# A fused hybrid layer on eight cores: loads of the start reordered over three queues, constant products before x, shorter routing, three raw buffers

## The chip, the cores and the metric

The kernel runs on the eight cores of one Trainium2 chip, one sequence of 128 tokens by 512 features a core, with no exchange between cores. Each core holds all the work of its sequence and reads all weights itself, about 70 MB. The metric is the device time in microseconds of the slowest core; the time of the kernel before is the median of three runs.

## The reference

Four parts follow each other on a sequence x of 128 x 512 (all in fp32 unless said):

```python
# 1 dense layer with two of eight low-rank experts
base = x @ W.T;  logits = x @ Wr.T;  logits[:, lang] += 5.0
topw, topi = top_k(logits, 2);  gates = one_hot(topi) * softmax(topw)      # summed over the two
x1 = base + 2.0 * sum_e gates[:, e] * ((x @ A[e].T) @ B[e].T)
# 2 mamba2 block: 128 heads of 64, 8 groups, state 128, kernel 4, one chunk of 128 steps
gate, hBC, dt = split(x1 @ in_proj_w.T);  hBC = silu(conv1d(hBC) + conv_b)
dt = softplus(dt + dt_bias);  L = exp(segsum(-exp(A_log) * dt))
y = ((C @ B.T) * L) @ (hs * dt) + D * hs
x2 = x + (rmsnorm_by_group(y * silu(gate)) * norm_weight) @ out_proj_w.T   # acc
# 3 dense layer with the low-rank adapter of one labeler
x3 = x2 @ W2.T + 0.5 * (x2 @ lora_A[label]) @ lora_B_w.T
# 4 rmsnorm, and a gated feed-forward whose activations and weights are rounded to int8 by row
q, s = quant(rmsnorm(x3) * w);  h = silu(q @ Wgq.T * s * wsg) * (q @ Wuq.T * s * wsu)
out = x2 + quant(h) @ Wdq.T * scales
```

The two sums with x and x2 are the kernel's: its tile acc starts as a load of x_tok and takes the groups of part 2.

## The kernel before

Each engine has a hand-written program; semaphores join them. The order within an engine, and within its DMA queue, is the order of its program.

**Start.** SyncE (lines 304 to 327) issues every load: x transposed (xT), the router's weight (crt), cond_at (cat), the language id (idi), the dense weight cond_wt in two halves by output columns (cwt, four pieces of 1 KB a partition each, lines 308 to 310), cond_bt, in_wdt, and between the 1 MB pieces of in_w (load_w, line 285) small parameters: dt_bias and a_log (hpar), conv_w and conv_b (cw, cb), D, the norm weight and the label. TensorE (936 to 956) takes the logits when x and crt have landed, then x by cond_at (lows), then 16 products of the dense weight (32 passes, an fp32 product being two) over four banks, with the transpose of the gates (949) between the third and the fourth tile; four products with cond_bt (cbt) close the sums. VectorE routes in a chain in which each step waits for the one before (649 to 679): 15 steps to the difference of the two highest logits, ScalarE's exponential (545), six steps and the spread of the gates. The result is hT.

**dt.** One product by in_wdt, softplus over ScalarE, GpSimd and VectorE (553 to 562, 412 to 427), and then three bf16 parts of -exp(A_log) dt. SyncE waits for them (329), stores them to DRAM (331), waits for the stores (334), and reads them back as rows by head (336); acc and the first piece of out_w are issued between, the further weights after it. 

**Quads.** 36 pieces of in_w are projected: four for B and C (project_conv 0 to 3), then 16 quads of 8 heads, each with a conv piece and a gate piece. project (958) is 16 products of 128 columns, 32 passes. A conv piece takes ScalarE's base (495), VectorE's twelve taps (701) and ScalarE's silu (507). project_conv(c) may start when the taps of piece c - 2 are done, as two banks alternate. spread(q) (985) takes the decay rows of the quad's heads into two banks, eight products of 128 columns with a column of pick as selector; VectorE scans them (716), ScalarE exponentiates (519), VectorE multiplies by G (724). turn_hs (1005) transposes hs, VectorE makes X (728), scan_product (1017) is 16 products. The gate multiplies (740), ScalarE applies the norm weight (526), and out_product (1041), eight products of 512 columns a quad, adds into a bank. TensorE's order over q is that of lines 1080 to 1117: transpose, conv piece of quad q + 2, spread(q + 1), scan product q, gate piece q + 1, out product q - 1, raw unit. For q = 1 the out product of quad 0 is the first product with wo (out_w).

**Raw units.** 15 units of the feed-forward's weights (11 of 512 KB, 4 of 704 KB) are rounded on the way, one a quad: SyncE loads one into one of two raw buffers (295), VectorE takes its scales (raw_scales, 760), GpSimd rounds it (round_raw 429, keep_raw 437), TensorE transposes it (turn_raw, 996), ScalarE keeps it (534). TensorE waits in turn_raw for GpSimd. Unit 0 is scaled between the taps of pieces 1 and 2 (784). GpSimd also selects the adapter (select_lora, 445), after unit 0 and before the quads. SyncE's loop over q (342 to 349) loads raw unit q + 1, two pieces of in_w and a piece of out_w; each load waits for its buffer, and all loads behind it in the queue wait too.

**End.** The last sum, the adapter layer, norm and feed-forward (1119 to 1194), which the change leaves as they are.

## Time and profile before

| | |
|---|---|
| median of three runs | 288.04 us (286.51 to 314.34) |
| profiled execution | 287.55 us |
| its spans by core, 0 to 7 | 284.8, 279.7, 280.3, 285.8, 282.3, 284.1, 284.7, 281.2 us |
| TensorE, VectorE, ScalarE, GpSimd busy on core 3 | 94, 75, 52, 28% |
| DMA on core 3 | 70.06 MB, mean 245 GB/s; 192 and 151 GB/s from 35 to 40 and 40 to 45 us, 338 and 355 GB/s in the ten us before |

The slowest core is core 3. The busy share of TensorE is an average: it waits at the start, in the stretch up to 75 us and at the end, and hardly between. The times of the sections below are those of the profiled execution, in us from the first instruction of the core that is named.

### The profile page before, as it was taken

The page shows a single profiled execution, that of the slowest core. Times are in us where ns is not written, and L with a number is a line of the kernel's source. Part 1 is how long each engine was busy: PE and PEld are TensorE (multiplying, and loading weights), DVE is VectorE, ACT ScalarE, POOL GpSimd, SP SyncE. Part 2 cuts the span into 40 slices and gives each one's busy share as a digit, 9 for nine tenths or more (in the row PEclk, how much of TensorE's full clock was granted, in tenths as well). Part 3 has the DMA queues.
Part 4 walks back from the last instruction along what each step waited for, and adds up shares of the span by engine and source line. Part 5 has one row for each costly group of instructions (what it writes and reads, how often), then busy time and mean ns, then how long its engine had stood idle before and what let it go on. Part 6 is the DMA issues. An engine that isn't in the chain of part 4 may idle for free.

```text
span 285.8 us, 5488 instructions; the slowest of 8 cores (279.7 to 285.8 us)
## 1 busy us (share of the span) xinstructions
PE 267.5 (94%) x2082; PEld 217.9 (76%) x2082; DVE 214.0 (75%) x538; ACT 147.9 (52%) x292; POOL 79.0 (28%) x122
## 2 busy tenths in 40 slices
PE   4798897995999999999999999999999999999995
PEld 4698896995797979797878878797979796745444
DVE  2437879566889959895988698699959898732584
ACT  1065448285287473737555665548383838451131
POOL 1023300364070550415050405331550322100140
PEclk9999998999999999999999999999999999999999
DMA  5899939999999999999999795988594220404201
GB/s 139 250 331 316 347 122 281 316 319 342 336 350 345 336 335 349 336 313 327 344 321 350 239 355 176 376 225 328 176 371 140 63 122 2 147 2 139 101 1 37
DMA packets 14705, 70.06 MB, mean 245 GB/s; under 512 B 3357, under 2 KB 4791, under 8 KB 7767
## 3 DMA queue, kind: packets, MB, share of 16 engines
q1 hardware_dynamic: 14679, 69.71, 72.8%
q8 instruction: 16, 0.26, 0.4%
q14 instruction: 10, 0.08, 0.1%
HBM read 69.33 MB, written 0.37 MB: 244 GB/s over the span
## 4 chain that ended last, share of the span: by engine, by line
PE 73%; DMA 14%; DVE 4%; SPq 4%; POOL 2%; issue 1%; ACT 1%; DVEq 0%; POOLq 0%
PE psG L962 18%; PE psO L1051 17%; PE psH L962 15%; DMA raw<-w_gate_up 7%; PE psY L1023 5%; DMA seg_rows<-parts 4%; DMA cwt<-cond_wt 3%; PE psS L992 3%; PE psH L1051 2%; PE psS L1002 2%; PE psT L1014 2%; PE psH L952 1%; SPq L288 1%; PE psH L1192 1%; PE psT L1029 1%
## 5 line engine op out<-in xcount | busy, mean ns | idle before, releaser
L962 PE MATMUL psH<-hT,wq 128*128 128x128 f32 x640 | 75.1, 276 | 2.4 <-DVE cv L701 2.0
L962 PEld LDWEIGHTS psH<-hT,wq 128*128 128x128 f32 x640 | 73.0, 192 | 3.0 <-DVE cv L701 2.4
L701 DVE SCALAR_TENSOR_TENSOR cv<-psH,cw,cv 128x127 f32<-128x127 f32 (+2 forms) x240 | 63.0, 336 | 4.3 <-ACT cv L495 4.3
L962 PE MATMUL psG<-hT,wq 128*128 128x128 f32 x512 | 62.9, 282 | 2.1 <-DMA wq<-in_w 2.1
L962 PEld LDWEIGHTS psG<-hT,wq 128*128 128x128 f32 x512 | 60.0, 196 | 3.7 <-DMA wq<-in_w 2.2
L495 ACT ACTIVATE cv<-psH,cb,cw 128x128 f32<-128x128 f32 x80 | 30.1, 456 | 45.8 <-PE psH L962 45.6
L1051 PE MATMUL psO<-wo,xn 128*128 128x512 f32 x112 | 50.6, 593 | 0.0
L386 POOL TENSOR_TENSOR sq<-sq 128x256 f32<-128x256 f32 x15 | 11.7, 781 | 116.5 <-ACT sq L532 116.5
L716 DVE TENSOR_TENSOR_SCAN LM<-psS,keep_gt 128x512 f32<-128x512 f32 x32 | 37.2, 1202 | 0.0
L1051 PEld LDWEIGHTS psO<-wo,xn 128*128 128x128 f32 x112 | 20.1, 190 | 19.8 <-issue 15.7
L526 ACT ACTIVATE xn<-xg,ncol 128x128 f32<-128x128 f32 x64 | 20.4, 388 | 26.3 <-DVE xg L740 26.3
L728 DVE TENSOR_TENSOR X<-psT,dts 128x512 f32<-128x512 f32 x16 | 11.0, 689 | 23.7 <-PE psT L1014 23.7
L519 ACT ACTIVATE LM<-LM 128x512 f32<-128x512 f32 x32 | 19.2, 626 | 14.8 <-DVE LM L716 14.7
L434 POOL TENSOR_SCALAR raw<-raw,finv 128x512 f32<-128x512 f32 (+1 forms) x26 | 22.6, 880 | 11.5 <-DVE finv L770 11.5
L766 DVE TENSOR_REDUCE fmax<-raw 128x2 f32<-128x1024 f32 (+1 forms) x15 | 19.8, 1320 | 7.8 <-DMA raw<-w_gate_up 7.8
L724 DVE TENSOR_TENSOR LM<-LM,G 128x512 f32<-128x512 f32 x32 | 24.0, 792 | 0.8 <-ACT LM L519 0.8
L1023 PE MATMUL psY<-LM,X 128*64 128x128 f32 x256 | 17.5, 279 | 3.0 <-DVE X L728 3.0
L734 DVE SCALAR_TENSOR_TENSOR y<-hs,dcol,psY 128x128 f32<-128x128 f32 x64 | 17.5, 333 | 1.3 <-PE psY L1023 1.3
L1023 PEld LDWEIGHTS psY<-LM,X 128*64 128x64 f32 x256 | 13.6, 136 | 5.4 <-DVE X L728 3.9
L443 POOL TENSOR_SCALAR q_raw<-raw 128x1024 bf16<-128x1024 f32 (+1 forms) x15 | 16.9, 1130 | 1.3
L507 ACT ACTIVATE hs<-cv 128x512 f32<-128x512 f32 x20 | 12.7, 634 | 6.1 <-DVE cv L701 6.0
L1002 PEld LDWEIGHTS psS<-ident_b,q_raw 128*128 128x128 bf16 x132 | 8.6, 98 | 6.9 <-issue 6.8
(212 smaller groups left out, 276.7 us busy)
## 6 DMA issues: line engine op xcount, KB each, us to landing
wq<-in_w SPq DMA_DIRECT2D x36, 1024.0 KB, 14.1
wo<-out_w SPq DMA_DIRECT2D x16, 1024.0 KB, 11.2
raw<-w_gate_up SPq DMA_DIRECT2D x11, 512.0 KB, 13.6
raw<-w_down SPq DMA_DIRECT2D x4, 704.0 KB, 6.7
gu_s<-ws_dram SPq DMA_DIRECT2D x1, 1408.0 KB, 6.1
cwt<-cond_wt SPq DMA_DIRECT2D x2, 512.0 KB, 7.7
c2wt<-cond_wt SPq DMA_DIRECT2D x1, 1024.0 KB, 4.7
lat<-lora_at SPq DMA_DIRECT2D x1, 320.0 KB, 10.6
```

What stands on the lines that cost most here:

```text
L434: last = nc.gpsimd.tensor_scalar(part, part, finv[:, u % 2, i:i + 1], ROUND, ALU.mult, ALU.add)
L495: last = A(cv[c % 2][:, i, :], psH[c % 2][:, i * P:(i + 1) * P], ACT.Identity, bias=cb[:, n:n + 1], scale=cw[:, n, PAD:PAD + 1])
L519: A(part, part, ACT.Exp).then_inc(exp_done, 1)
L526: A(xn[q % 2][:, i, :], xg[q % 2][:, i, :], ACT.Copy, scale=ncol[:, QT * q + i:QT * q + i + 1]).then_inc(xn_done, 1)
L701: V.scalar_tensor_tensor(cv[c % 2][:, i, back_:SEQ], psH[c % 2][:, i * P:i * P + SEQ - back_], cw[:, QT * c + i, k:k + 1], cv[c % 2][:, i, ...
L716: V.tensor_tensor_scan(LM[q % 2][:, half * QH // 2:(half + 1) * QH // 2, :].rearrange("p h t -> p (h t)"), psS[half][:], keep_gt[:].rearra ...
L724: V.tensor_tensor(LM[q % 2][:, heads, :], LM[q % 2][:, heads, :], G[:, heads, :], ALU.mult).then_inc(m_done, 1)
L734: V.scalar_tensor_tensor(y2[:, i, :], hs[(NBC + q) % 2][:, i, :], dcol[:, QT * q + i:QT * q + i + 1], psY[:, i * P:(i + 1) * P], ALU.mult, ...
L766: V.tensor_reduce(fmax[:, 0:n], data, AX.X, ALU.max, apply_absolute_value=True).then_inc(raw_stats, 1)
L962: last = M(ps[:, t * P:(t + 1) * P], wq[i % W_SLOTS][:, k, t * P:(t + 1) * P], hT[:, k, :], start=k == 0, stop=k == KT - 1)
L1023: last = M(psY[HP * (h % 2):HP * (h % 2 + 1), h // 2 * P:(h // 2 + 1) * P], X[q % 2][:, h, :], LM[q % 2][:, h, :], start=True, stop=True)
L1051: last = M(out_bank(q)[:], xn[q % 2][:, i, :], wo[q % WO_SLOTS][:, i, :], start=q % 2 == 0 and i == 0, stop=q % 2 == 1 and i == QT - 1)
```

## The change

- **Loads.** SyncE now issues xT, then cond_wt in two halves by k (one piece of 4 KB a partition each), cond_at, cond_bt, in_wdt, and then only large pieces: w0 to w3, raw 0, w4 to w7, raw 1, w8, wo 0, and in the loop raw q + 2, w 2q + 9 and 2q + 10, wo q + 1; acc moves to q = 1, lat and lbt to q = 3. ScalarE's queue issues crt and idi, waits for the first half of cond_wt, and issues the seven small loads. It does so ahead of its first activation.
- **Decay rows.** GpSimd issues the store (one DMA for three parts, with the head outermost in DRAM), waits for it, and issues the three loads of rows. Rows lie by quad, so spread(q) is one product of 512 columns a half in place of four of 128.
- **TensorE's start.** 18 products of constants (256 columns, bf16) before x, 6 after the logits; the 16 products of the dense weight go by halves of k, ahead of cond_at and of the gates' transpose.
- **Routing.** VectorE's max of eight gives both highest logits in one instruction; several steps are joined, and the waits are only those that the data needs. The exponential comes after step 5. The factor 2 moves to the copy of lows.
- **Raw units.** Three buffers in place of two. raw_scales(0) moves behind the taps of piece 2, select_lora to quad 6, the wait for acc to quad 3.

```diff
+WARM_START, WARM_LOAD = 18, 6
 WARM_NORM, WARM_ROUND = 12, 16
 W_SLOTS = 6
 WO_SLOTS = 4
+RAW_SLOTS = 3
...
+        warm = sb("warm", [P, 2 * P], BF16)
...
-        rows = sb("rows", [PARTS * PICK, NH // PICK, SEQ], BF16)
+        rows = sb("rows", [PARTS * PICK, QH, SEQ], BF16)
...
-        seg_rows = nc.dram_tensor("seg_rows", [PARTS, NH, SEQ], BF16).ap()
+        seg_rows = nc.dram_tensor("seg_rows", [NH, PARTS, SEQ], BF16).ap()
...
             def load_raw(u):
 
-                need(sy, raw_kept, u - 1)
-                to, at = raw[u % 2], raw_loaded[u % 2]
+                need(sy, raw_kept, u - RAW_SLOTS + 1)
+                to, at = raw[u % RAW_SLOTS], raw_loaded[u % RAW_SLOTS]
                 if u < N_GU:
                     sy.dma_start(to[:, 0:GU_UNIT * DM].rearrange("p (i d) -> p i d", i=GU_UNIT), w_gate_up[u]).then_inc(at, 16)
                 else:
                     sy.dma_start(to[:], w_down[u - N_GU]).then_inc(at, 16)
 
             sy.dma_start(xT[:], x_t).then_inc(x_loaded, 16)
-            sy.dma_start(crt[:], cond_rt).then_inc(x_loaded, 16)
+            for half in range(2):
+                rows_ = slice(half * KT // 2, (half + 1) * KT // 2)
+                sy.dma_start(cwt[:, rows_, :], cond_wt[:, rows_, :]).then_inc(cwt_loaded[half], 16)
             sy.dma_start(cat_[:], cond_at).then_inc(cat_loaded, 16)
-            sy.dma_start(idi[:], spread_of(lang_id).to_broadcast([P, 1])).then_inc(lang_loaded, 16)
-            for half in range(2):
-                cols = slice(half * DM // 2, (half + 1) * DM // 2)
-                sy.dma_start(cwt[:, :, cols], cond_wt[:, :, cols]).then_inc(cwt_loaded[half], 16)
             sy.dma_start(cbt[:], cond_bt).then_inc(cbt_loaded, 16)
             sy.dma_start(wdt[:], in_wdt).then_inc(wdt_loaded, 16)
-            sy.dma_start(hpar[:, 0:1], column_of(dt_bias)).then_inc(head_loaded, 16)
-            sy.dma_start(hpar[:, 1:2], column_of(a_log)).then_inc(head_loaded, 16)
-            load_w(0)
-            sy.dma_start(cw[:], conv_w).then_inc(conv_loaded, 16)
-            sy.dma_start(cb[:], conv_b).then_inc(conv_loaded, 16)
-            load_w(1)
-            load_w(2)
-            sy.dma_start(dcol[:], d_col).then_inc(par_loaded, 16)
-            sy.dma_start(ncol[:], norm_col).then_inc(par_loaded, 16)
-            sy.dma_start(lab_i[:], spread_of(label_id).to_broadcast([P, 1])).then_inc(par_loaded, 16)
-            load_w(3)
-            for u in range(PRE_UNITS):
-                load_raw(u)
-            for i in range(4, W_SLOTS):
+            for i in range(W_SLOTS):
                 load_w(i)
-
-            sy.wait_ge(dt_pool, DT_STEPS)
-            for r in range(PARTS):
-                sy.dma_start(seg_rows[r], parts[:, r, :]).then_inc(seg_stored, 16)
-            sy.dma_start(acc[:], x_tok).then_inc(acc_loaded, 16)
-            load_wo(0)
-            sy.wait_ge(seg_stored, 16 * PARTS)
-            for r in range(PARTS):
-                sy.dma_start(rows[PICK * r:PICK * (r + 1)], seg_rows[r].rearrange("(g j) t -> j g t", j=PICK)
-                             ).then_inc(rows_loaded, 16)
+                if i == 3:
+                    load_raw(0)
             load_w(6)
             load_w(7)
-            sy.dma_start(lat[:], lora_at).then_inc(lora_loaded, 16)
-            sy.dma_start(lbt[:], lora_bt).then_inc(lora_loaded, 16)
+            load_raw(1)
+            load_w(8)
+            load_wo(0)
             for q in range(NQ):
-                if unit_of(q) is not None:
-                    load_raw(unit_of(q))
-                for i in (2 * q + 8, 2 * q + 9):
-                    if i < NBC + 2 * NQ:
-                        load_w(i)
+                if q < N_UNITS - 2:
+                    load_raw(q + 2)
+                if 2 * q + 9 < NBC + 2 * NQ:
+                    load_w(2 * q + 9)
+                if 2 * q + 10 < NBC + 2 * NQ:
+                    load_w(2 * q + 10)
                 if q + 1 < NQ:
                     load_wo(q + 1)
+                if q == 1:
+                    sy.dma_start(acc[:], x_tok).then_inc(acc_loaded, 16)
+                if q == 3:
+                    sy.dma_start(lat[:], lora_at).then_inc(lora_loaded, 16)
+                    sy.dma_start(lbt[:], lora_bt).then_inc(lora_loaded, 16)
...
+            GP.dma_start(seg_rows, parts[:]).then_inc(seg_stored, 16)
+            pool.wait_ge(seg_stored, 16)
+            for r in range(PARTS):
+                GP.dma_start(rows[PICK * r:PICK * (r + 1)], seg_rows[:, r, :].rearrange("(j g) t -> j g t", g=QH)
+                             ).then_inc(rows_loaded, 16)
...
-            select_lora()
             for q in range(NQ):
+                if q == 6:
+                    select_lora()
...
+            spread_of = lambda a: a.rearrange("(a n) -> a n", a=1)
+            column_of = lambda a: a.rearrange("(h a) -> h a", a=1)
+            act.dma_start(crt[:], cond_rt).then_inc(crt_loaded, 16)
+            act.dma_start(idi[:], spread_of(lang_id).to_broadcast([P, 1])).then_inc(lang_loaded, 16)
+
+            act.wait_ge(cwt_loaded[0], 16)
+            act.dma_start(hpar[:, 0:1], column_of(dt_bias)).then_inc(head_loaded, 16)
+            act.dma_start(hpar[:, 1:2], column_of(a_log)).then_inc(head_loaded, 16)
+            act.dma_start(cw[:], conv_w).then_inc(conv_loaded, 16)
+            act.dma_start(cb[:], conv_b).then_inc(conv_loaded, 16)
+            act.dma_start(dcol[:], d_col).then_inc(par_loaded, 16)
+            act.dma_start(ncol[:], norm_col).then_inc(par_loaded, 16)
+            act.dma_start(lab_i[:], spread_of(label_id).to_broadcast([P, 1])).then_inc(par_loaded, 16)
+            act.wait_ge(route, 5)
+            A(st["e"][:], st["diff"][:], ACT.Exp).then_inc(route_exp, 1)
             act.wait_ge(low_done, 1)
-            A(lows[:], psS[1][:, 0:SEQ], ACT.Copy).then_inc(low_copied, 1)
-            act.wait_ge(route, 15)
-            A(st["e"][:], st["diff"][:], ACT.Exp).then_inc(route_exp, 1)
+
+            A(lows[:], psS[1][:, 0:SEQ], ACT.Copy, scale=2.0).then_inc(low_copied, 1)
...
+            V.memset(warm[:], 1.0).then_inc(warm_ready, 1)
...
-            best(rt["logit"], "max1", "key1", "one1")
-            step(V.scalar_tensor_tensor(rt["rest"][:], rt["one1"][:], -3e38, rt["logit"][:], ALU.mult, ALU.add))
-            best(rt["rest"], "max2", "key2", "one2")
-            step(V.tensor_tensor(st["diff"][:], st["max2"][:], st["max1"][:], ALU.subtract))
-            assert count[0] == 15
...
+            V.max(rt["best"][:], rt["logit"][:]).then_inc(route, 1)
+            after(4)
+            max1, max2 = rt["best"][:, 0:1], rt["best"][:, 1:2]
+            V.tensor_tensor(st["diff"][:], max2, max1, ALU.subtract).then_inc(route, 1)
+            V.scalar_tensor_tensor(rt["key1"][:], rt["logit"][:], max1, down[:], ALU.is_equal, ALU.mult).then_inc(route, 1)
+            V.scalar_tensor_tensor(rt["key2"][:], rt["logit"][:], max2, down[:], ALU.is_equal, ALU.mult).then_inc(route, 1)
+            after(6)
+            V.tensor_reduce(st["k1"][:], rt["key1"][:], AX.X, ALU.max).then_inc(route, 1)
+            after(8)
+
+            V.tensor_scalar(rt["taken"][:], rt["key1"][:], st["k1"][:], -2.0 * NE, ALU.is_equal, ALU.mult).then_inc(route, 1)
+            after(9)
+            V.tensor_tensor(rt["left"][:], rt["key2"][:], rt["taken"][:], ALU.add).then_inc(route, 1)
             dve.wait_ge(route_exp, 1)
-            step(V.tensor_scalar(st["den"][:], st["e"][:], 1.0, None, ALU.add))
-            step(V.reciprocal(st["w1"][:], st["den"][:]))
-            step(V.tensor_tensor(st["w2"][:], st["e"][:], st["w1"][:], ALU.mult))
-            step(V.tensor_scalar(rt["gate2"][:], rt["one2"][:], st["w2"][:], 2.0, ALU.mult, ALU.mult))
-            step(V.tensor_scalar(rt["gate"][:], rt["one1"][:], st["w1"][:], 2.0, ALU.mult, ALU.mult))
-            step(V.tensor_tensor(rt["gate"][:], rt["gate"][:], rt["gate2"][:], ALU.add))
+            V.tensor_scalar(st["den"][:], st["e"][:], 1.0, None, ALU.add).then_inc(route, 1)
+            after(10)
+            V.tensor_reduce(st["k2"][:], rt["left"][:], AX.X, ALU.max).then_inc(route, 1)
+            after(11)
+            V.reciprocal(st["w1"][:], st["den"][:]).then_inc(route, 1)
+            after(13)
+            V.tensor_tensor(st["w2"][:], st["e"][:], st["w1"][:], ALU.mult).then_inc(route, 1)
+            V.tensor_scalar(rt["gate1"][:], rt["key1"][:], st["k1"][:], st["w1"][:], ALU.is_equal, ALU.mult).then_inc(route, 1)
+            after(14)
+            V.tensor_scalar(rt["gate2"][:], rt["left"][:], st["k2"][:], st["w2"][:], ALU.is_equal, ALU.mult).then_inc(route, 1)
+            after(16)
+            V.tensor_tensor(rt["gate"][:], rt["gate1"][:], rt["gate2"][:], ALU.add).then_inc(route, 1)
+            after(17)
...
+                if c == 2:
...
-            dve.wait_ge(acc_loaded, 16)
...
+                if q == 3:
+                    dve.wait_ge(acc_loaded, 16)
...
-            pe.wait_ge(x_loaded, 32)
+            def keep_awake(products):
+
+                for _ in range(products):
+                    M(psO[:, 0:2 * P], warm[:, 0:P], warm[:], start=True, stop=True)
+
+            pe.wait_ge(warm_ready, 1)
+            keep_awake(WARM_START)
+            pe.wait_ge(x_loaded, 16)
+            pe.wait_ge(crt_loaded, 16)
             for k in range(KT):
                 last = M(psS[0][:, 0:NE], xT[:, k, :], crt[:, k, :], start=k == 0, stop=k == KT - 1)
             last.then_inc(logits_done, 1)
+            keep_awake(WARM_LOAD)
+            for half in range(2):
+                pe.wait_ge(cwt_loaded[half], 16)
+                for o in range(KT):
+                    for k in range(half * KT // 2, (half + 1) * KT // 2):
+                        M(psC[o][:, 0:SEQ], cwt[:, k, o * P:(o + 1) * P], xT[:, k, :], start=k == 0, stop=False)
             pe.wait_ge(cat_loaded, 16)
             for k in range(KT):
                 last = M(psS[1][:, 0:SEQ], cat_[:, k, :], xT[:, k, :], start=k == 0, stop=k == KT - 1)
             last.then_inc(low_done, 1)
-            for o in range(KT):
-                if o == KT - 1:
-
-                    pe.wait_ge(consts, 7)
-                    pe.wait_ge(gexp_done, 1)
-                    turn(psT[:, 0:SEQ], gexp[:].rearrange("p e r -> p (e r)"), ident[:]).then_inc(gt_done, 1)
-                pe.wait_ge(cwt_loaded[o * 2 // KT], 16)
-                for k in range(KT):
-                    M(psC[o][:, 0:SEQ], cwt[:, k, o * P:(o + 1) * P], xT[:, k, :], start=k == 0, stop=False)
+            pe.wait_ge(consts, 7)
+            pe.wait_ge(gexp_done, 1)
+            turn(psT[:, 0:SEQ], gexp[:].rearrange("p e r -> p (e r)"), ident[:]).then_inc(gt_done, 1)
...
-                    for n in range(QH // 2):
-                        h = QH * q + half * QH // 2 + n
-                        last = M(psS[half][:, n * P:(n + 1) * P], pick[:, h % PICK:h % PICK + 1].to_broadcast([PARTS * PICK, P]),
-                                 rows[:, h // PICK, :], start=True, stop=True)
-                    last.then_inc(seg_ready, 1)
+                    M(psS[half][:], pick[:, q:q + 1].to_broadcast([PARTS * PICK, P]),
+                      rows[:, half * QH // 2:(half + 1) * QH // 2, :], start=True, stop=True).then_inc(seg_ready, 1)
```


Left out: the declarations of semaphores, and the places where `u % 2` of the raw buffers becomes `u % RAW_SLOTS`.

## Rows read from the trace of the kernel before

**Rows 1.** The page: its first line, and TensorE's busy time.
```profile
span 285.8 us, 5488 instructions; the slowest of 8 cores (279.7 to 285.8 us)
...
PE 267.5 (94%) x2082; PEld 217.9 (76%) x2082; DVE 214.0 (75%) x538; ACT 147.9 (52%) x292; POOL 79.0 (28%) x122
```

**Rows 2.** The cores: span and mean granted TensorE clock, one of eight.
```profile
core 1: 279.7 us, clock 0.998
```

**Rows 3.** The chain of waits, core 3: start us, us, what.
```profile
25.89 12.61 DMA seg_rows<-parts
...
46.57 20.15 DMA raw<-w_gate_up
...
96.56 0.55 PE psS L992 x8
...
109.80 0.55 PE psS L992 x8
```

**Rows 4.** The timeline of the start, core 3: start us, us, engine, line, operation.
```profile
0.79 1.28 ACT L543 ACT_TABLE_LOAD   x1 [0.79 <-PEq L1247]
...
3.89 1.88 PE L938 MATMUL psS<-crt,xT 128*128 128x8 f32 x8 [3.89 <-DMA crt<-cond_rt]
...
9.44 0.20 ACT L545 ACTIVATE s_e<-s_diff 128x1 f32<-128x1 f32 x1 [1.19 <-DVE s_diff L670]
...
10.04 3.79 PE L952 MATMUL psH<-xT,cwt 128*128 128x128 f32 x16 [2.12 <-DMA cwt<-cond_wt]
...
11.06 0.23 DVE L679 COPY gexp<-r_gate 128x128 f32<-128x128 f32 x1
...
14.61 0.27 PE L949 MATMUL psT<-ident,gexp 128*128 128x128 f32 x1
...
14.72 1.06 PE L952 MATMUL psY<-xT,cwt 128*128 128x128 f32 x8
...
17.42 3.74 PE L962 MATMUL psH<-hT,wq 128*128 128x128 f32 x32
```

**Rows 5.** The same timeline, core 3: SyncE's issues of small loads, first and last of seven.
```profile
6.42 0.59 SPq L313 DMA_DIRECT2D hpar<-dt_bias  x1
...
13.14 0.43 SPq L322 DMA_DIRECT2D lab_i<-label_id  x1
```

**Rows 6.** The timeline of core 1 from its first projection on.
```profile
18.26 7.31 PE L962 MATMUL psH<-hT,wq 128*128 128x128 f32 x64
...
25.26 0.43 POOL L426 TENSOR_TENSOR parts<-t_xa,parts 128x128 bf16<-128x128 f32 x1
...
27.16 3.84 PE L962 MATMUL psH<-hT,wq 128*128 128x128 f32 x32 [1.48 <-DVE cv L701]
...
30.61 1.21 DVE L766 TENSOR_REDUCE fmax<-raw 128x2 f32<-128x1024 f32 x1
...
64.07 1.09 PE L1023 MATMUL psY<-LM,X 128*64 128x128 f32 x16 [0.73 <-DVE X L728]
...
68.77 3.60 PE L1051 MATMUL psO<-wo,xn 128*128 128x512 f32 x8
```

**Rows 7.** The timeline of core 3, the same stage.
```profile
47.26 5.47 PE L962 MATMUL psG<-hT,wq 128*128 128x128 f32 x32 [2.08 <-DMA wq<-in_w]
...
70.21 1.09 PE L1023 MATMUL psY<-LM,X 128*64 128x128 f32 x16 [2.98 <-DVE X L728]
...
74.91 3.60 PE L1051 MATMUL psO<-wo,xn 128*128 128x512 f32 x8
```

**Rows 8.** Stages of core 3: stretch, length, busy us (instructions) of PE, PEld, DVE, ACT, POOL, granted clock, DMA share, GB/s.
```profile
0.00:8.00 8.00, 3.95 (x16) 3.56 (x16) 2.83 (x17) 1.32 (x2) 1.31 (x11) 1.00 0.62 140
8.00:14.00 6.00, 3.96 (x19) 3.96 (x20) 2.52 (x14) 0.46 (x3) 0.00 (x0) 1.00 0.90 271
...
45.00:50.00 5.00, 2.92 (x19) 2.75 (x17) 5.00 (x13) 4.95 (x8) 0.00 (x0) 0.79 0.95 277
```

**Rows 9.** The timeline of core 3 near the end: bf16 products of 512 columns.
```profile
266.15 2.76 PE L1125 MATMUL psH<-guT,ident_b 128*128 128x512 bf16 x12
```

48 lines of the change are left out of this document (21 added, 27 removed).

## The prediction, made before the changed kernel was run

> **What bounds the kernel now.** I read the page first, then the cores, the chain of waits, the timeline of the start and the stages. The page: TensorE is busy 94% of the slowest core's 285.8 us [rows 1]; the profiled execution took 287.55 us, 1.75 more than its span and 0.5 under the median of 288.04. In the middle nothing but TensorE sets the time: in the chain one quad of heads follows the other every 13.24 us (96.56 to 109.80) [rows 3]. So the question is what lies ahead of that stretch. Core 1 ends at 279.7 us, 6.1 earlier than core 3, at the same work [rows 2]. Both cores need exactly 210.9 us from the start of the first product with wo to their end (279.7 - 68.77, 285.8 - 74.91) [rows 6, 7]. The kernel is therefore three terms: the start of the first projection (A, 17.42 on core 3, 18.26 on core 1), from there to the first product with wo (B, 57.5 on core 3, 50.5 on core 1), and the rest (C, 210.9) [rows 4, 6, 7].
>
> Core 3's 7.0 us in B are loads that come late. SyncE stores the decay parts and then stands until they have landed, 12.61 us, behind 1 MB loads on its own queue; nothing is issued meanwhile. The gate weights come late (TensorE waits 2.08, and the 32 passes behind the wait take 5.47 instead of 3.84, as the granted clock falls to 0.79 in that stretch), and a raw load takes 20.15 us to land, which makes VectorE late and TensorE wait 2.98 [rows 3, 7, 8].
>
> **A, the head.** Before: the logits start at 3.89, the dense weight (1 KB pieces) has landed at 10.04, its first 16 passes take 3.79 us at the lower clock level of 1.2 GHz, its last 8 take 1.06 at 2.4 GHz, the transpose of the gates starts at 14.61 and the first projection 2.8 us later [rows 4].
> After, TensorE's own path: VectorE fills a tile and 18 products of 256 columns run. Twelve of 512 columns in bf16 take 2.76 us at 2.4 GHz [rows 9], so one of 256 takes 0.115 there and 0.23 at 1.2 GHz: 4.1 us, from 1.0 to 5.1, if the clock stays low. That puts the logits 1.2 us later than now, but they and all behind them run up to twice as fast: logits 0.9, six products 0.7, 32 passes of the dense weight 3.8, eight of cond_at 0.9. The transpose could start at 11.5, the first projection at 14.3.
> The Trainium skill, in "TensorE: Matmul & The Clock Gate", Part 1, says that the array starts throttled and that activity releases it. The trace agrees: 16 passes in 3.79 us at the start, 8 in 1.06 later [rows 4].
>
> The other path ends later, I think. The exponential of the routing now stands on ScalarE behind nine DMA issues, seven of which wait for the first half of the dense weight. x and that half are 786 KB; stretches of the trace give 140 GB/s over the first 8 us and 271 over the next 6, with 1 KB pieces and start-up in it [rows 8]. I estimate that 4 KB pieces land at 5.3 us (bounds 4.9 and 6.6). Seven issues: on SyncE the same seven took 0.43 to 0.90 each, 4.1 in all (first 0.59, last 0.43) [rows 5]; I take 4.0 (bounds 3.3 and 5.0). Then ScalarE loads its table, 1.28 us; today that happens at 0.79, where ScalarE has nothing ahead of it [rows 4]. Whether it stays first is not shown. I put it behind the issues, since the load belongs to the first activation's line. Exponential at 10.6.
> The Trainium skill, in "ScalarE: Activation LUTs", section "Step-by-step: what each stage is for", says that the compiler places the load right before the ACTIVATE that needs it. By it the load is behind the issues, as assumed; the trace can't tell, as the first activation has nothing else before it.
>
> The routing itself shrinks from 15 steps in a row before the exponential to about 8, at 0.2 us each; it is ready near 7.5 to 8.5 us and hides behind the issues. Max8 has no row here; its bounds are one small operation of 0.2 us and eight, 1.6, and both are hidden. From the exponential to the spread gates it is eight steps as before, 1.85 (9.44 to 11.29) [rows 4]; with one more step 2.0. Transpose at 12.7, first projection 2.8 later: **A = 15.5** (bounds 14.3 by TensorE alone, 17.6 with all long ends). Moved to ScalarE's and GpSimd's queues, the small loads no longer stand between SyncE's big ones; conv, head and label parameters are needed from 4 us after A on, 9 us or more after their issue.
>
> **B, the middle.** Core 1 is the model, 50.5. Its wait of 1.48 before projection 2 stays: ScalarE's base and VectorE's taps stand between [rows 6]. Its 0.73 before the second scan product goes, because the raw unit behind it comes from three buffers. The move of the raw scales (1.2 us and two small operations [rows 6]) behind the taps of quad 2 frees projection 4 and delays taps 3; I take zero, bounds -0.4 and +0.6. Are the weights there? Without SyncE's stall the order is w0 to w5, raw 0, w6, w7, raw 1, w8, wo 0, raw 2, w9. Counting bytes at today's rates (1.12 MB by 8 us, 2.75 by 14, then 0.32 to 0.34 MB a us [rows 8]) w0 is there at about 16 at worst, w6 at 38 against a need at 42, w9 (15.7 MB) at 53 against 56. Margins of 3 to 5 us, so no wait. The spread of the decay rows goes from eight products of 128 columns, 0.55 us [rows 3], to two of 512, 0.43 to 0.46 [rows 9]: 0.12 less, three times in B. **B = 50.5 - 0.7 - 0.4 - 0.1 = 49.3.**
>
> GpSimd's queue: the parts are ready 7.4 us after A (25.69 against 18.26) [rows 6]. GpSimd issues one store, waits, issues three loads and only then can round raw unit 0, whose scales are ready about 19.2 after A; the decay rows are needed at 26.3. So store plus issues hide while they take under 11.8 us. No row shows a GpSimd DMA; bounds: nothing, and the 12.61 of the same bytes on SyncE's queue plus three issues of about 0.5 [rows 3, 5]. I take about 4 us, hidden, because it no longer stands behind megabytes of its own queue.
>
> **C, the rest.** 13 spreads, 0.12 each: **209.3**. VectorE's, ScalarE's and SyncE's new order (select_lora at quad 6, acc, lat and lbt later) fits in time in which TensorE is the bound; without that cover select_lora would cost some 4 us once.
>
> **Sum:** 15.5 + 49.3 + 209.3 = 274.1; + 1.75 = 275.9; + 0.5 to the median = **276.4 us**, 4.0% less.
>
> **The rivals.**
> 1. As forecast, ScalarE's path or TensorE's own setting the head: 275.2 (A = 14.3) to 278.5 (A = 17.6). Chance 0.60.
> 2. The clock falls in TensorE's idle time ahead of the gates' transpose (some 1.2 us, and 0.9 before the next product). For: waits of 2.08 us ended at 1.2 GHz, 1.6 us lost on 32 passes. Against: after the wait of 2.98 the passes took 3.84 [rows 7]. 278 to 280.5. Chance 0.10.
> 3. GpSimd's store is no faster than SyncE's: 12.61 + 1.5 is 2.3 over the slack, up to 4 with a slow row load: 279 to 281. Chance 0.10. The Trainium skill, in "DMA: Bandwidth & Descriptors", section "Issuing engines are not separate DMA queues", says that a DMA from any engine runs on the same 16 DMA engines and that another issuer only saves issue time; section "Queues, rings and completion order" says that each of these goes round the queues in turn. The first by itself would give this rival, the second the forecast; no run here shows which.
> 4. Loads are the limit after all: the margins of 3 to 5 us are gone on the slowest core, and waits like core 3's (2.08 + 1.6 + 2.98) return: 283. Chance 0.12.
> 5. **Slower than before:** the decay rows make two trips in turn through GpSimd's queue. If each takes as long as core 3's raw load (20.15) [rows 3], the rows land 7.4 + 40.3 = 47.7 after A against a need at 26.3: 21.4 us of wait, 298 us. It decides from 18 us a trip (over 293.8). Against: the same row loads took TensorE no wait today. Chance 0.03.
> 6. Better than worked out (the wait of 1.48 goes too, loads at full rate): 272 to 275. Chance 0.05.
>
> **How the numbers follow.** The time is that of rival 1's likeliest point. The range 273.5 to 282.5 takes in cases 1, 2, 3 and 6 and a little of 4. Two per cent, about what a measurement of this kernel can tell from no change, is 5.8 us: faster means under 282.3. Cases 1, 2, 3 and 6 lie there (0.85) and a quarter of 4 (0.03): 0.88. Within 2%: 0.09. Slower: 0.03.
>
> **What the changed profile would show.** Right: constant products from 1 to 5 us, passes of the dense weight at half their present time, the first projection at 14.3 to 17.6, the exponential behind ScalarE's seven issues and a table load at about 10.6, no drop of DMA between 35 and 45 us, no wait of TensorE on wq, granted clock 1.00 between 45 and 60 us, 49 us from the first projection to the first product with wo, 209 from there, all eight cores within 2 us. Wrong: rounding of raw unit 0 later than 20 us after the first projection (rival 3), waits on wq or raw (rival 4), slow passes after 12 us (rival 2), TensorE waiting for decay rows (rival 5).

## The result and the profile after

| | before | after |
|---|---|---|
| median beside each other on one chip | 288.23 us (286.51 to 314.34) | 315.36 us (314.32 to 316.07) |
| ratio | | 1.095, 95% interval 1.088 to 1.102 |
| profiled execution, its slowest core | 287.55, 285.8 us | 314.98, 313.2 us |

The forecast was 276.4 us. The page of after (core 2), and its cores, answer [rows 1, 2]:

```profile
span 313.2 us, 5335 instructions; the slowest of 8 cores (285.9 to 313.2 us)
PE 297.4 (95%) x2008; PEld 236.7 (76%) x2010; DVE 211.0 (67%) x535; ACT 148.7 (47%) x292; POOL 80.8 (26%) x126
PEclk9588688888888888888888888999999999999999
```

```profile
core 0: 289.9 us, clock 0.982
...
core 5: 312.8 us, clock 0.888
core 6: 285.9 us, clock 0.988
```

TensorE is busy 30 us longer than before [rows 1] at less work. Four cores (2 to 5) end at 311.7 to 313.2 us, the other four at 285.9 to 289.9. So there are two things to explain: why cores 0, 1, 6 and 7 end at 285.9 to 289.9, where those of before end at 279.7 to 285.8 and 274 was forecast, and where the 23 us between the two groups come from.

**The head, on core 6.** Its timeline, to be held against [rows 4, 6]:

```profile
1.25 4.02 PE L955 MATMUL psO<-warm 128*128 128x256 bf16 x18 [1.25 <-DVE warm L642]
5.06 1.72 PE L962 MATMUL psS<-crt,xT 128*128 128x8 f32 x8
...
8.74 2.08 PE L969 MATMUL psH<-xT,cwt 128*128 128x128 f32 x8 [0.67 <-DMA cwt<-cond_wt]
...
14.82 1.06 PE L972 MATMUL psS<-xT,cat 128*128 128x128 f32 x8
15.72 0.27 PE L976 MATMUL psT<-ident,gexp 128*128 128x128 f32 x1
...
22.36 2.05 PE L1081 MATMUL psO<-hT,wdt 128*128 128x128 f32 x8 [4.63 <-ACT hT L558]
24.20 8.87 PE L986 MATMUL psH<-hT,wq 128*128 128x128 f32 x64
...
75.22 3.60 PE L1072 MATMUL psO<-wo,xn 128*128 128x512 f32 x8
```

```profile
12.53 1.28 ACT L550 ACT_TABLE_LOAD   x1 [12.53 <-issue]
13.82 0.20 ACT L550 ACTIVATE s_e<-s_diff 128x1 f32<-128x1 f32 x1
...
21.85 0.20 ACT L555 ACTIVATE hpar<-hpar 128x1 f32<-128x1 f32 x1 [5.66 <-DMA hpar<-a_log]
21.96 0.26 ACT L558 ACTIVATE hT<-psH 128x128 f32<-128x128 f32 x1
```

ScalarE waits 5.66 us for hpar, and the copies of hT stand behind that instruction in its program, so TensorE, which has closed the sums at 17.7, waits 4.63 us for hT. The kernel before has the same order, and its trace (core 3) shows how near hpar and these copies already were:

```profile
13.99 0.20 ACT L547 ACTIVATE hpar<-hpar 128x1 f32<-128x1 f32 x1 [4.35 <-DMA hpar<-a_log]
```

The copy of hT behind it started at 16.04, so hpar had 2 us to spare there. After its wait in the changed kernel TensorE works at the lower clock level: the granted clock between 20 and 28 us is 0.57, eight passes of wdt take 2.05 us where they take 1.08 at 2.4 GHz, and 64 passes of the first two projections take 8.87 in place of 7.31 [rows 6]. A is 24.20 where 15.5 was forecast. The issues of core 6, up to 45 us (KB each, median us from issue to landing), show what came late; above them its timeline at three of the issues:

```profile
9.08 0.47 ACTq L543 DMA_DIRECT2D hpar<-a_log  x1
9.58 0.63 ACTq L544 DMA_DIRECT2D cw<-conv_w  x1
...
12.03 0.47 ACTq L548 DMA_DIRECT2D lab_i<-label_id  x1
```

```profile
cwt<-cond_wt SPq DMA_DIRECT2D x2, 512.0 KB, 7.9
...
cw<-conv_w ACTq DMA_DIRECT2D x1, 160.0 KB, 15.4
seg_rows<-parts POOLq DMA_DIRECT2D x1, 96.0 KB, 5.8
rows<-seg_rows POOLq DMA_DIRECT2D x3, 32.0 KB, 6.7
cb<-conv_b ACTq DMA_DIRECT2D x1, 40.0 KB, 17.0
dcol<-d_col ACTq DMA_DIRECT2D x1, 32.0 KB, 18.8
ncol<-norm_col ACTq DMA_DIRECT2D x1, 32.0 KB, 21.2
...
hpar<-a_log ACTq DMA_DIRECT2D x1, 0.5 KB, 12.7
lab_i<-label_id ACTq DMA_DIRECT2D x1, 0.5 KB, 23.3
```

Half a kilobyte takes 12.7 and 23.3 us. Issue plus landing gives 21.8 for a_log, 25.0 for cw (160 KB), and 35.3 for the label (0.5 KB), with cb, dcol and ncol between at 27.3, 29.8 and 32.7: here the loads of this queue land one every 2.3 to 3.2 us, whatever their size, beside SyncE's megabytes. VectorE takes the label ahead of the taps of piece 1, which projection 3 waits for. On core 6 it waits 1.06 us for the label, and TensorE then only 0.26 us. On cores 0, 1 and 7 the label landed 2 us later. Core 0:

```profile
37.78 0.15 DVE L792 CAST lab_f<-lab_i 128x1 f32<-128x1 int32 x1 [3.44 <-DMA lab_i<-label_id]
...
41.33 5.28 PE L986 MATMUL psH<-hT,wq 128*128 128x128 f32 x32 [2.64 <-DVE cv L715]
```

TensorE waits 2.3 to 2.6 us before projection 3 on these three cores, and the clock falls once more, to 0.62 to 0.68 in the window from 40 to 44 us. (The wait of 1.17 us before projection 2, which all four cores have, is not the label's: it is the one of 1.48 in [rows 6].)

**The stretch, on core 5.** Two windows at its beginning, one in it and two at its end (length, busy us of PE, PEld, DVE, ACT, POOL, granted clock, DMA share, GB/s):

```profile
30.00:34.00 4.00, 2.82 (x26) 2.58 (x24) 3.17 (x12) 1.99 (x6) 2.61 (x6) 0.99 0.79 258
34.00:38.00 4.00, 4.00 (x30) 4.00 (x31) 0.37 (x3) 0.68 (x2) 0.00 (x0) 0.81 0.96 377
...
100.00:104.00 4.00, 4.00 (x12) 1.88 (x11) 1.34 (x4) 1.60 (x5) 2.72 (x5) 0.81 0.41 100
...
186.00:190.00 4.00, 4.00 (x31) 3.67 (x29) 4.00 (x14) 0.22 (x2) 0.00 (x0) 0.81 0.84 266
190.00:194.00 4.00, 4.00 (x38) 3.47 (x37) 3.97 (x9) 3.15 (x7) 0.00 (x0) 0.87 0.82 289
```

The table leaves out the windows between. From 34 to 192 us the granted clock of core 5 is 0.81 in every window, and after it 1.00. TensorE is busy nearly without a gap in it, at 0.81 of its pace: 158 us at 0.81 is 128 us of work, which is 30 us lost at most; 23 are seen. The kernel before has such a time in one of its four executions on this chip (314.34 us), the changed kernel in all four. Whether the change causes it is the second question.

### The profile page after: what moved, and what is told of

It is laid out like the page before. It is cut to its first block, busy times and chain, and to the rows that moved or that the text cites. A ratio compares the mean times of both kernels' runs of the same rounds, so it can differ in the third digit from the quotient of the medians.

```text
span 313.2 us, 5335 instructions; the slowest of 8 cores (285.9 to 313.2 us)
## 1 busy us (share of the span) xinstructions
PE 297.4 (95%) x2008; PEld 236.7 (76%) x2010; DVE 211.0 (67%) x535; ACT 148.7 (47%) x292; POOL 80.8 (26%) x126
## 4 chain that ended last, share of the span: by engine, by line
PE 82%; DMA 11%; DVE 4%; ACTq 1%; ACT 1%; issue 1%; POOL 0%; SPq 0%; DVEq 0%
PE psH L986 22%; PE psG L986 21%; PE psO L1072 17%; DMA lab_i<-label_id 8%; PE psY L1044 6%; PE psS L1014 3%; PE psS L1023 3%; PE psT L1035 3%; DMA cwt<-cond_wt 2%; PE psH L1072 2%; DVE cv L715 1%; PE psH L1213 1%; PE psT L1050 1%; PE psS L1167 1%; PE psY L1167 1%
## 5 line engine op out<-in xcount | busy, mean ns | idle before, releaser
L986 PE MATMUL psH<-hT,wq 128*128 128x128 f32 x640 | 86.2, 301 | 2.8 <-DVE cv L715 2.8
L986 PEld LDWEIGHTS psH<-hT,wq 128*128 128x128 f32 x640 | 84.3, 217 | 3.3 <-DVE cv L715 3.3
L986 PE MATMUL psG<-hT,wq 128*128 128x128 f32 x512 | 67.9, 297 | 0.0
L986 PEld LDWEIGHTS psG<-hT,wq 128*128 128x128 f32 x512 | 64.8, 210 | 2.5 <-issue 2.5
L1072 PE MATMUL psO<-wo,xn 128*128 128x512 f32 x112 | 56.1, 647 | 0.0
L1072 PEld LDWEIGHTS psO<-wo,xn 128*128 128x128 f32 x112 | 21.8, 206 | 22.5 <-issue 19.7
L513 ACT ACTIVATE LM<-LM 128x512 f32<-128x512 f32 x32 | 19.2, 626 | 9.1 <-DVE LM L730 9.0
L738 DVE TENSOR_TENSOR LM<-LM,G 128x512 f32<-128x512 f32 x32 | 23.0, 763 | 0.0
L1044 PEld LDWEIGHTS psY<-LM,X 128*64 128x64 f32 x256 | 15.0, 147 | 7.6 <-issue 6.8
L533 ACT ACTIVATE guT<-psS 128x1024 bf16<-128x1024 bf16 x11 | 11.2, 1022 | 19.5 <-PE psS L1023 19.5
L780 DVE TENSOR_REDUCE fmax<-raw 128x2 f32<-128x1024 f32 (+1 forms) x15 | 19.8, 1318 | 0.0
L1044 PE MATMUL psY<-LM,X 128*64 128x128 f32 x256 | 19.2, 297 | 0.0
```

Of the source, the lines that this page charges most:

```text
L513: A(part, part, ACT.Exp).then_inc(exp_done, 1)
L738: V.tensor_tensor(LM[q % 2][:, heads, :], LM[q % 2][:, heads, :], G[:, heads, :], ALU.mult).then_inc(m_done, 1)
L780: V.tensor_reduce(fmax[:, 0:n], data, AX.X, ALU.max, apply_absolute_value=True).then_inc(raw_stats, 1)
L986: last = M(ps[:, t * P:(t + 1) * P], wq[i % W_SLOTS][:, k, t * P:(t + 1) * P], hT[:, k, :], start=k == 0, stop=k == KT - 1)
L1044: last = M(psY[HP * (h % 2):HP * (h % 2 + 1), h // 2 * P:(h // 2 + 1) * P], X[q % 2][:, h, :], LM[q % 2][:, h, :], start=True, stop=True)
L1072: last = M(out_bank(q)[:], xn[q % 2][:, i, :], wo[q % WO_SLOTS][:, i, :], start=q % 2 == 0 and i == 0, stop=q % 2 == 1 and i == QT - 1)
```

## The experiments

They ran on four more occasions, on chips called B, C, B again and D here, and are read in two ways. A "stretch" is a long time on some cores at a granted clock of 0.81, as on core 5 above. Cores without a stretch at 0.81 show what the edit does to the work; the share of executions with one shows what it does to the clock. For the first, the spans of such cores are given, and the ratio where both kernels had executions without a stretch.

### Constant products and small loads, one at a time

Four kernels on chip B. a_nowarm is the changed kernel with

```diff
-WARM_START, WARM_LOAD = 18, 6
+WARM_START, WARM_LOAD = 0, 0
```

a_smallsp has the nine small loads back on SyncE's queue, between the large ones as before (shown for hpar; the label, cw, cb, dcol, ncol, crt and idi alike); a_smallsp_nowarm has both edits; b_warm is the kernel before with the 24 constant products.

```diff
+            sy.dma_start(hpar[:, 0:1], column_of(dt_bias)).then_inc(head_loaded, 16)
+            sy.dma_start(hpar[:, 1:2], column_of(a_log)).then_inc(head_loaded, 16)
             for i in range(W_SLOTS):
                 load_w(i)
...
-            act.wait_ge(cwt_loaded[0], 16)
-            act.dma_start(hpar[:, 0:1], column_of(dt_bias)).then_inc(head_loaded, 16)
-            act.dma_start(hpar[:, 1:2], column_of(a_log)).then_inc(head_loaded, 16)
```

a_nowarm: 

> The changed kernel without its 24 constant products. If these products are what brings the stretch at a granted clock of 0.81 (from about 32 us to 191 us on four cores, worth 23 us), all cores end at 284 to 292 us and the time is 286 to 294. If the stretch comes from eight cores that all stand in the head and start together, or from something later, it stays: 312 to 318 on four cores. The wait of TensorE for hT (4.6 us) and the late landing of hpar (12.7 us) stay in either case.

a_smallsp: 

> The changed kernel with all nine small loads back on SyncE's queue, at the places that they had before; the constant products stay. If a queue of their own made them late (hpar landed after 12.7 us, the label after 23 to 26), the first projection starts 6 to 8 us earlier, at 15 to 18 us instead of 24.2, VectorE doesn't wait for the label, and a core that isn't slowed ends at 274 to 281. If the stretch at 0.81 comes from eight cores standing in the head and starting together, it goes too and the time is 276 to 283; if it comes from the constant products, it stays and the time is 298 to 308. If the late loads are only the order of issue, landing times stay over 10 us.

a_smallsp_nowarm: 

> The small loads back on SyncE's queue and no constant products. Either of the two as cause of the clock: no stretch at 0.81, 276 to 284 us, the head 1 to 3 us longer than with the products. If the stretch stays here, it comes from neither (from the later stages, or from chance): 298 to 308.

b_warm: 

> The kernel before with the 24 constant products ahead of and behind the logits, nothing else. If the products bring the stretch at 0.81: 308 to 316 us in most executions, where the kernel before has it in one of four. If they only take the dense weight's passes to the higher clock: 285 to 289.

| kernel | median us | cores without a stretch | executions with a stretch |
|---|---|---|---|
| before | 307.07 | 280.9 to 292.4 | 7 of 7 |
| a_nowarm | 319.91 | 285.7 to 291.5 | 6 of 6 |
| a_smallsp | 322.44 | 279.2 to 281.6 | 5 of 5 |
| a_smallsp_nowarm | 311.96 | 278.0 to 282.3 | 4 of 4 |
| b_warm | 317.59 | 280.8 to 290.8 | 6 of 6 |

On this chip every kernel had the stretch, the one before too, so its absolute times don't compare with those of the first chip, and no expectation on the whole time could be read. What can be read: without the constant products the cores end where they do with them (a_smallsp_nowarm 278.0 to 282.3 against a_smallsp 279.2 to 281.6; before 280.9 to 292.4 against b_warm 280.8 to 290.8). With the small loads on SyncE's queue they end some 8 us earlier (a_smallsp_nowarm against a_nowarm's 285.7 to 291.5). A is 18.8 to 20.3 on the eight cores of a_smallsp: some 5 us earlier, where 6 to 8 were expected. TensorE's wait for hT is gone (core 0; the second projection waits for its weight for a moment instead):

```profile
18.70 1.08 PE L1082 MATMUL psO<-hT,wdt 128*128 128x128 f32 x8
19.62 3.74 PE L987 MATMUL psH<-hT,wq 128*128 128x128 f32 x32
23.77 3.84 PE L987 MATMUL psH<-hT,wq 128*128 128x128 f32 x32 [0.41 <-DMA wq<-in_w]
```

### When the small loads are issued

Chip C. e_after is the changed kernel itself. e_early takes out one wait:

```diff
-            act.wait_ge(cwt_loaded[0], 16)
```

e_smallact is the kernel before with nothing but the nine small loads on ScalarE's queue, seven of them behind the same wait. e_best is a_smallsp_nowarm again.

e_after: 

> The changed kernel once more, word for word, as the yardstick of the three kernels that run beside it. Two causes are at stake. (1) The small loads on ScalarE's own queue land late (hpar 9.9 to 12.7 us after its issue), so the first projection starts at about 24.2 us on every core, and a core whose clock stays at 1.00 ends at 285.9 to 289.9 us. (2) A stretch of 158 us at a granted clock of 0.81, beginning at 22 to 48 us, costs a core some 23 us. If cause 2 belongs to the change, this kernel shows it on a chip on which the kernel before does not, and its time is 312 to 317 us. If it belongs to the chip, both kernels have it or neither, and without it this one gives 289 to 292 us.

e_early: 

> The changed kernel, but ScalarE does not wait for the first half of the dense weight: all nine small loads are issued from 0.1 us on. If they are late because their own queue takes turns, piece by piece, with SyncE's 4 KB pieces (896 pieces of the seven loads over 16 engines, 56 turns of about 0.47 us), they take the same number of turns from 1.5 us on: hpar lands at 10 to 13 us and the wait of 4.6 us before the first projection goes, A falls from 24.2 to 18 to 19, the label lands at some 27 us. The price: the turns are taken from the dense weight, which lands up to 1 us later. Cores with a clock of 1.00 end at 280 to 284 us. If instead a small load on ScalarE's queue has a fixed long latency (10 us or more whatever runs beside it), hpar lands at 12 to 15 us and nothing else changes; if it is only the depth of SyncE's queue that counts, hpar lands at 6 us.

e_smallact: 

> The kernel before with one part of the change: the nine small loads are issued by ScalarE, crt and the language id at once, the other seven after the first half of the dense weight. If the move of these loads is what made the head longer, ScalarE waits 3 to 6 us for hpar, the first projection starts at 21 to 25 us instead of 17.4 to 18.3, the taps wait for the label, and cores with a clock of 1.00 end 4 to 8 us later than those of the kernel before (279.7 to 285.8): 286 to 292. If the head's length comes from the other parts (order of SyncE's loads, 4 KB pieces, routing), they end where those of the kernel before do.

e_best: 

> The changed kernel without the constant products and with the nine small loads on SyncE's queue, between its large ones as in the kernel before; the candidate for the fastest. Cores with a clock of 1.00 ended at 277.9 to 282.3 us. If the stretch at 0.81 comes of the longer and common wait in the head or of the constant products, it is gone here and the time is 281 to 285 us, 1 to 2.5% under the kernel before. If it comes of the fuller supply of TensorE from 25 to 50 us (no stall of SyncE's queue, loads without a gap), or of the chip, it stays and the time is 307 to 312 us.

| kernel | without a stretch, us | ratio to before | cores without a stretch | executions with a stretch |
|---|---|---|---|---|
| before | 289.46 to 290.44 | | 281.8 to 288.7 | 10 of 13 |
| e_after | 292.67 to 293.80 | 1.012 (1.007 to 1.016) | 286.8 to 292.1 | 0 of 4 |
| e_early | 281.49 (one) | | 278.2 to 280.2 | 4 of 5 |
| e_smallact | 289.75 to 290.90 | 1.001 (0.997 to 1.004) | 285.3 to 289.2 | 6 of 11 |
| e_best | none | | 278.9 to 281.4 | 4 of 4 |

e_after tells what the change does to the work: where no stretch comes it is **1.2% slower**, a difference clear of the noise but under 2%, and not 9.5%. (In the medians of this occasion it is even ahead, 293.50 against 308.17 us, as the kernel before had the stretch in most executions.) e_early shows which loads cost it. Core 1, its issues and TensorE:

```profile
2.18 0.45 ACTq L542 DMA_DIRECT2D hpar<-a_log  x1
...
6.78 0.64 ACTq L547 DMA_DIRECT2D lab_i<-label_id  x1
```

```profile
cwt<-cond_wt SPq DMA_DIRECT2D x2, 512.0 KB, 7.9
...
hpar<-a_log ACTq DMA_DIRECT2D x1, 0.5 KB, 8.8
lab_i<-label_id ACTq DMA_DIRECT2D x1, 0.5 KB, 18.2
```

```profile
17.29 1.08 PE L1080 MATMUL psO<-hT,wdt 128*128 128x128 f32 x8
18.21 7.31 PE L985 MATMUL psH<-hT,wq 128*128 128x128 f32 x64
...
67.99 3.60 PE L1071 MATMUL psO<-wo,xn 128*128 128x512 f32 x8
```

hpar has landed at 11.0 (2.18 + 8.8) and the label at 25.0, 10 us earlier than in the changed kernel. The first is inside the 10 to 13 that was expected if the small loads take turns with SyncE's pieces; the 6 us expected if only the depth of SyncE's queue counts are out. A fixed latency, for which 12 to 15 was expected, is out too: hpar landed at up to 12.5 on another core, but the same load took 8.8 to 10.3 us from its issue in place of 12.7, and the label 18.2 to 19.2 in place of 23.3 and more. That turns are the mechanism is the reading that fits, and not shown: the landings are less even here, 0.3 us (a_log to cw) to 5.0 us (ncol to label) apart. A falls by 6.0 us, to 18.21, the clock stays at 2.4 GHz, and the wait for the label is gone. Over the eight cores A is 18.2 to 19.8 and B 49.8 where no stretch came, against 24.2 to 26.1 and 51.7 to 55.9 in e_after. Only the wait was taken out, and the dense weight did not come later for it (7.9 us from issue to landing in both).

e_smallact shows the same loss in the kernel before, core 3:

```profile
20.95 0.20 ACT L550 ACTIVATE hpar<-hpar 128x1 f32<-128x1 f32 x1 [5.89 <-DMA hpar<-a_log]
...
34.23 0.15 DVE L781 CAST lab_f<-lab_i 128x1 f32<-128x1 int32 x1 [2.01 <-DMA lab_i<-label_id]
```

Its A is 22.43 against 17.42 on the same core of before, as expected. But the kernel's time did not grow: B is 74.73 - 22.43 = 52.3 against 57.5 on core 3. What starts 5 us later waits less for gate weights and raw loads. So in the kernel before, most of the head's loss is paid back by waits further down; in the changed kernel, which has no such waits left, it counts in full. Not all is paid back: the mean over the cores, in executions without a stretch, is 287.2 us against 285.3, and only the slowest core ends where it did. The expected end of 286 to 292 came out, but as no loss of the kernel's time: my yardstick was one profiled execution of another chip, where it should have been the executions beside it.

One more number of this pair bears on the pieces. The language id, issued at 1.23 on ScalarE's queue in both kernels, landed after 7.6 us beside the dense weight in 4 KB pieces, and after 4.4 us beside xT, cat and the same weight in 1 KB pieces; the first half of the dense weight was there at 8.7 and at 9.1 us. The larger pieces did not bring the megabytes earlier, but the small load beside them came later. As size and order differ together here, which of the two did it stays open.

### Whether dense work sets off the stretch

Chip B again, on a later occasion. f_early and f_after are e_early and e_after; f_thin1 is e_early with zeros in the first five projections:

```diff
+            V.memset(nil[:], 0.0).then_inc(warm_ready, 1)
...
-            def project(i, ps):
+            def project(i, ps, thin=False):
...
+                        if thin and k % 1 == 0:
+                            M(psS[0][:, 0:2 * P], nil[:, 0:P], nil[:], start=True, stop=True)
...
-                project(i, psH[c % 2])
+                project(i, psH[c % 2], thin=c <= NBC)
```

and f_thin4 has `k % 4 == 3`.

f_early: 

> The changed kernel with ScalarE's small loads issued at once, again, as the yardstick of the two kernels beside it. In the last round one execution had no stretch at 0.81 (281.5 us), four had one from about 33 us to 192 us on two to six cores (307.4 to 307.6 us). If the stretch comes of TensorE's continuous work from about 18 us on, it comes again in most executions; cores without it end at 278 to 280 us.

f_thin1: 

> As the yardstick, but in the first five projections (about 18 to 40 us) a bf16 product of 256 columns of zeros follows each fp32 product of 128 columns; the stretch at 0.81 has begun in that time so far. The zeros take 0.115 us each, 80 of them 9.2 us, of which some 2 fill TensorE's waits for the taps: cores at 1.00 end at 285 to 287 us. If the stretch is set off by how dense TensorE's real work is in this time, it stays away and the kernel's time is 287 to 289 us; if it is set off by the first dense work whenever that comes, it begins only after the last zeros, at about 50 us, and the time is 313 to 315; if it belongs to the chip and to chance alone, the share of executions with it is that of the yardstick.

f_thin4: 

> As f_thin1 with a quarter of the dose: zeros after every fourth product, 20 of them, 2.3 us, nearly all inside TensorE's waits for the taps. Cores at 1.00 end at 279 to 281 us. Density as the trigger: fewer slowed cores than in the yardstick, more than in f_thin1; a time of 281 to 283 us where none is. Otherwise as the yardstick.

f_after: 

> The changed kernel word for word, a third time. On the first chip all four executions had the stretch at 0.81, on another none had. Of which chip this is, the kernel before beside it tells. If the stretch comes of the chip alone, this kernel and the others have it in like shares; if the late start of the projections (A = 24.2) keeps it away, as on the last chip, this kernel has it less often than the yardstick and gives 292.5 to 294 us.

| kernel | without a stretch, us | ratio to before | executions with a stretch |
|---|---|---|---|
| before | 287.24 to 290.86 | | 3 of 13 |
| f_early | 280.98 to 282.08 | 0.974 (0.968 to 0.980) | 3 of 6 |
| f_thin1 | 287.57 to 288.64 | 0.996 (0.993 to 0.999) | 2 of 11 |
| f_thin4 | 282.36 to 282.97 | 0.977 (0.972 to 0.983) | 0 of 4 |
| f_after | 292.38 to 294.15 | 1.014 (1.007 to 1.020) | 2 of 5 |

The same chip that gave the kernel before a stretch in seven of seven executions now gave it in three of thirteen. The changed kernel, 0 of 4 on chip C, has it here in two of five. So the share depends on the occasion far more than on the kernel. With zeros it was 2 of 15, without 3 of 6: suggestive, and too few. The price of the zeros was as expected (285.3 and 279.4 on core 0 of the profiled executions, against 279.4).

### Which small load, and the zeros once more

Chip D. g_hpar is the changed kernel with two lines moved; g_thin4 and g_early are f_thin4 and e_early.

```diff
+            act.dma_start(hpar[:, 0:1], column_of(dt_bias)).then_inc(head_loaded, 16)
+            act.dma_start(hpar[:, 1:2], column_of(a_log)).then_inc(head_loaded, 16)
             act.wait_ge(cwt_loaded[0], 16)
-            act.dma_start(hpar[:, 0:1], column_of(dt_bias)).then_inc(head_loaded, 16)
-            act.dma_start(hpar[:, 1:2], column_of(a_log)).then_inc(head_loaded, 16)
```

g_hpar: 

> The changed kernel with hpar's two loads (dt_bias and a_log) issued ahead of ScalarE's wait for the dense weight, right behind the language id; the other five small loads stay behind the wait. It splits the head's loss in two. hpar then takes its turns before the other small loads and lands at 11 to 13 us; ScalarE's wait before hT goes, the clock does not fall, and the first projection starts at 17.5 to 19 instead of 24.2 to 26. But cw, cb and the label land as late as in the changed kernel, at 33 to 36 us, and now the taps are wanted 6 us earlier: VectorE waits for the label 6 to 9 us instead of 1 to 3. If so, cores at 1.00 end at most 1 to 2 us earlier than the changed kernel's (286.7 to 292), and both loads are limits in turn. If hpar alone is the loss, they end where the kernel with all small loads issued early ends, at 277 to 280 us.

g_thin4: 

> The kernel f_thin4 again (all small loads issued early, zeros after every fourth product of the first five projections), in more executions. Last time four of four had no stretch at 0.81, with 2.3% less than the kernel before. If the zeros keep the stretch away, at most one execution in six or more has it here; if it was chance, its share is that of the kernel without zeros beside it (so far 7 of 11).

g_early: 

> The kernel with all small loads issued early and without zeros, a third time, as the yardstick of g_thin4 on the same chip. 280.9 to 282.1 us without the stretch at 0.81, about 307 with it; by the shares so far, in more than half of its executions.

On this chip the clock fell in another form, in all kernels and executions: again and again for some 12 to 16 us, on cores 0 to 3 most. Core 2 of g_early:

```profile
44.00:72.00 28.00, 27.95 (x236) 24.25 (x236) 26.73 (x61) 19.85 (x37) 6.65 (x9) 1.00 0.99 335
72.00:88.00 16.00, 16.00 (x106) 12.48 (x105) 11.70 (x28) 10.33 (x19) 7.58 (x11) 0.83 1.00 329
88.00:102.00 14.00, 14.00 (x112) 11.06 (x111) 9.84 (x24) 7.20 (x15) 3.42 (x6) 0.99 1.00 334
102.00:118.00 16.00, 16.00 (x108) 12.60 (x106) 12.25 (x28) 8.36 (x17) 4.94 (x8) 0.82 1.00 344
```

The medians: before 299.91, g_hpar 297.43, g_thin4 294.43, g_early 294.98 us. Two executions stand apart, one of nine of g_hpar (323.38 us) and one of eight of g_early (313.40 us, cores 4 to 7 at a mean clock of 0.87 to 0.88): they look like the long stretch on top, but no trace shows how their clock went in time. The kernel before (11 executions) and g_thin4 (8) had none like them. The zeros kept the short falls away in no execution. Whether they keep the long one away stays open: with zeros it came in 2 of 23 executions of the last two occasions, in e_early beside them in 4 of 14, the execution of 313.40 us counted. The order of the kernels is that of the chips before: both versions with early small loads are ahead of before, g_early by 1.6 and g_thin4 by 1.8% in the medians.

g_hpar splits the head's loss. Core 5, nearly undisturbed (283.1 us):

```profile
18.24 7.48 PE L986 MATMUL psH<-hT,wq 128*128 128x128 f32 x64
...
30.07 0.15 DVE L792 CAST lab_f<-lab_i 128x1 f32<-128x1 int32 x1 [2.97 <-DMA lab_i<-label_id]
...
33.60 3.84 PE L986 MATMUL psH<-hT,wq 128*128 128x128 f32 x32 [1.81 <-DVE cv L715]
```

With hpar alone early, A is 18.24, as with all loads early. The label then makes VectorE wait 2.2 to 5.0 us (not 6 to 9: it also landed earlier, 18.8 to 20.8 us after its issue). On cores 4 to 7, the less disturbed ones, TensorE waits 1.14 to 3.86 us before projection 3, and B is 51.9 to 52.7 on cores 4, 5 and 7 and 56.2 on core 6, where the wait was longest and the next 32 passes took 5.46 us; in g_early it is 50.0 to 51.0 on these cores. So hpar is the 6 us of A, and the label costs 1 to 2 us of B behind it, 6 on core 6. Both expectations had gone too far.

## Why the prediction was wrong, by its own steps

**The distance in the forecast's own terms.** On core 6 of after A is 8.7 us over the forecast, B 1.7 and C 1.4, together the 11.8 between 274.1 and 285.9; the slowest core without a stretch (289.9) adds 4.0, for the label above all, and the stretch 23.3 more, to 313.2.

**The bound and the division into three terms** held. C was 210.9 in [rows 6, 7] and is 285.9 - 75.22 = 210.7 on core 6 of after and 278.7 - 67.99 = 210.7 on core 1 of e_early.

**The step that failed** is the last sentence of A: "Moved to ScalarE's and GpSimd's queues, the small loads no longer stand between SyncE's big ones; conv, head and label parameters are needed from 4 us after A on, 9 us or more after their issue." They were costed at nothing. Two things were wrong in it. The landing: 9 us were thought ample for half a kilobyte, and it took 12.7 (hpar) to 23.3 us (label). And the need: hpar's exponential (L555) stands ahead of the copies of hT (L558) in ScalarE's program, so it is needed before A, at about 16, and not 4 us after it. The wait's cover had to be looked for on ScalarE, where nothing covers it. It cost A 6.0 us (24.20 against 18.21 in e_early), the lower clock included. Rival 2 had the mechanism of the falling clock, but for an idle time of 1.2 us ahead of the gates' transpose; on core 6 TensorE had none there, and the clock fell 6 us later, in the wait for hT.
The prediction cited the Trainium skill, "DMA: Bandwidth & Descriptors", section "Queues, rings and completion order", for the engines going round the queues in turn, and drew from it that GpSimd's queue would not stand behind megabytes. The same rule, followed for ScalarE's queue, might have warned: the page says there that an engine takes a whole packet of one queue before it turns to the next. The landings of the changed kernel fit it, 2.3 to 3.2 us apart whether the load has 0.5 or 160 KB; those of e_early, 0.3 to 5.0 us apart, show that there is no even price by it, and no run separates it from other ways of sharing the DMA engines.

**The dense weight** was forecast to land at 5.3 us (bounds 4.9 and 6.6) and landed at 8.7. In 1 KB pieces and behind three other loads it was 10.04 [rows 4]. This is the size of a term. The path over ScalarE (seven issues in 3.81 us, 4.0 forecast; the table load of 1.28 behind them, as assumed; the exponential at 13.82 in place of 10.6) and TensorE's own (from 8.74 on) both end near 15.7, where the gates' transpose starts; 12.7 was forecast. That e_early, with its exponential at 9.94, starts the transpose at 15.44 all the same shows that TensorE's path alone is that long. These 2.7 us are what even e_early's A of 18.21 misses 15.5 by.

**The constant products** ran as worked out (4.02 us; 4.1 forecast), and on core 6 did not bring the clock up in time: the logits took 1.72 us and not 0.9, and the 32 passes of the dense weight 6.1 (8.74 to 14.82) and not 3.8. It differs by core. On cores 1, 2 and 3 the logits took 0.96 us. On core 2 the wait of 2.16 us for the dense weight followed, and its first eight passes took 2.08 us all the same; on cores 1 and 3 they took 1.16, and cond_at was through at 13.7 and 13.9, but the gates' transpose waited for ScalarE's path until 15.84 and 16.18. So ScalarE's path alone is as long too, and neither core gained by it. Without the products the cores end at the same time.

**B** was forecast at 49.3 and is 67.99 - 18.21 = 49.8 in e_early: the order of SyncE's loads, the third raw buffer, no wait for wq, and the margins held. On core 6 of after it is 51.0 and on cores 0, 1 and 7 more, for the label. GpSimd's store landed after 5.8 us and its loads after 6.1 to 8.1. Store and issues of the loads took 7.7 us on core 6 where about 4 was forecast, and were hidden, as the slack was 11.8; rivals 3 and 5 did not come. Two slips in the forecast's working changed nothing: the 0.32 to 0.34 MB a us of its byte count stand in no line of [rows 8] (338 and 355 GB/s in the section on time and profile come nearest), and the last 0.1 taken off in B has no reason beside it.

**The spreads** were to save 0.12 us each by two products of 512 columns. They take 0.54 us in the chain of waits, as good as the 0.55 of eight of 128 [rows 3]: 0.12 sixteen times, 1.9 us, were not there, 1.6 of them in C.

**The second step that failed: a term put at nothing.** Without a stretch a core of the changed kernel has A 24.2 to 26.7, B 50.3 to 55.9 and C 210.6 to 211.0 (cores 0, 1, 6 and 7 of after, all of e_after and f_after), at most 292.1 us, and 1.8 us outside the span; the kernel's time in executions without a stretch is 292.4 to 294.2 on two chips. The 22 us above that, in 315.4, are the stretch at 0.81. The forecast took the clock of this stage as 1.00 and named no rival for it, although 314.34 stood among the times of before. On the four occasions on chips other than D, the first among them, the kernel before had a long stretch in 21 of 37 executions and the changed kernel in 6 of 13; on chip D the one before had none in 11. On chip C it is 10 of 13 against 0 of 4, the other way round than on the first chip. So no run here shows that the change brings the stretch about; four of four against one of four on the first chip remains as it is, and the cause of this larger part of the miss stays open. The Trainium skill, in "TensorE: Matmul & The Clock Gate", Part 1, tells of a peak-current limiter that takes a whole die to 13/16 of the clock once three of its cores run dense matmuls and holds it while the load lasts. The level agrees (0.81). The rest does not: here it took pairs of cores while others of the same die stayed at 1.00, and it let go after 158 us although the same work went on.

## What to carry to other kernels

A small load on a queue of its own is not a fast load: beside another queue's megabytes in 4 KB pieces the loads of the small queue landed one by one, the last of seven 18 to 26 us after its issue, so issue the one that is needed first at the head of its queue and before the megabytes are under way, or in the big queue itself ahead of them. Before a load is costed as hidden, look at what stands behind its first user in that engine's program, and not only at the user. And where one of the times of before lies 9% above the others, look at the clock of single cores before the change is judged: two versions can differ by 1% in their work and by 9% on the occasion.

The version that beats both where no stretch comes is the changed kernel without the one wait (e_early): 0.974 of before (0.968 to 0.980), 281.0 to 282.1 us. With a stretch it takes 306.6 to 307.6 us, as the kernel before does at best; it had one in 7 of 11 executions on chips B and C, the kernel before beside it in 13 of 26.

## What was not expected of the hardware

- A stretch at a granted clock of 0.81 that comes to two cores with neighbouring numbers together (2 and 3, 4 and 5, ...), begins between 22 and 51 us and has one length: on core 2 of e_early from 33.5 to 192.3 us, on core 2 of a_smallsp from 22.5 to 182, on core 4 of b_warm from 51 to 210. In a_smallsp_nowarm a second one began on cores 4 and 5 at about 267 us, after 27 us with a DMA share of only 0.27 to 0.31. What sets it off stays open: without constant products, with small loads on either queue, and with thinner first projections it came too.
- On another chip the same level came in pieces of 12 to 16 us, up to some 220 us.
- A landing of 23.3 to 25.9 us (cores 6 and 0 of after) for 0.5 KB, with nothing ahead of it on its queue but six other small loads.
- The clock level right after the constant products differs between the cores of one execution: the logits took 0.96 us on three cores of after, 1.15 on a fourth and 1.71 to 1.72 on the other four.
